# Storing a block's counts in 14 pieces during its own product pass, and moving ScalarE's product copy ahead of its clears

**Trace summary.** The page is one execution under the profiler, slowest core; times in us unless marked ns, Lnnn a source line. Parts: engine busy times, 40 slices in busy tenths (PEclk is TensorE's granted clock), DMA queues, the critical chain, the costliest instruction groups (busy, mean ns, idle before and its releaser), DMA issues.

```text
span 8045.0 us, 106831 instructions
## 1 busy us (share of the span) xinstructions
PE 6020.4 (75%) x32520; PEld 3949.1 (49%) x32520; DVE 5358.9 (67%) x11308; ACT 2437.4 (30%) x2998; POOL 5775.0 (72%) x5857
## 2 busy tenths in 40 slices
PE   5678887777766888888677777777777777777776
PEld 4555555555444555555544444444444444444444
DVE  8998877777755555555376666666666666666666
ACT  2111111111221000000044444444444444444454
POOL 7777666565547777777577777777777777777776
PEclk8899888888888998899788888888888888888888
DMA  4466667777758898898654444444444444444443
GB/s 124 147 203 238 229 227 250 245 251 248 243 197 293 292 311 306 306 321 303 195 168 130 130 128 131 132 132 130 132 133 130 134 134 131 133 135 132 135 132 104
DMA packets 598851, 1523.91 MB, mean 189 GB/s; under 512 B 157137, under 2 KB 290917, under 8 KB 587014
## 3 DMA queue, kind: packets, MB, share of 16 engines
q1 hardware_dynamic: 411075, 1133.17, 41.3%
q0 software_dynamic: 187200, 383.76, 16.2%
HBM read 1374.92 MB, written 141.47 MB: 188 GB/s over the span
## 4 chain that ended last, share of the span: by engine, by line
POOL 37%; issue 12%; DMA 1%; PE 0%; DVE 0%; ACT 0%; POOLq 0%; SPq 0%; DVEq 0%; ACTq 0%
POOL messages_rows L1704 37%; DMA messages_rows<-y_d,src_idx 1%; DVE messages_p_msg L1897 0%; PE messages_p_msg L1782 0%; PE messages_win L1743 0%; PE messages_p_hid L1776 0%; POOLq L1701 0%; ACT messages_gate L1818 0%; DMA messages_sums<-in_message_base 0%; ACT messages_product L1827 0%; ACT L1818 0%; PE messages_win L1544 0%; DVE messages_parts L1891 0%; PE messages_win L1761 0%; DVE messages_piece_stats L1559 0%
## 5 line engine op out<-in xcount | busy, mean ns | idle before, releaser
L1704 POOL DMA_INDIRECT messages_rows<-y_d,src_idx x3125 | 3040.5, 973 | 1002.0 <-issue 947.5
L1110 POOL DMA_INDIRECT sum_x_rows<-in_x,sum_x_edges x1525 | 1567.0, 1028 | 771.0 <-issue 428.1
L1110 POOL DMA_INDIRECT sum_z_rows<-z_d,sum_z_edges x1200 | 1166.2, 972 | 467.2 <-issue 414.7
L1782 PE MATMUL messages_p_msg<-Wm_e,messages_gated 128*128 128x128 f32 x6250 | 1011.5, 328 | 501.7 <-DVE messages_below L1907 501.3
L1782 PEld LDWEIGHTS messages_p_msg<-Wm_e,messages_gated 128*128 128x128 f32 x6250 | 934.7, 237 | 879.6 <-issue 878.4
L1897 DVE TENSOR_TENSOR messages_p_msg<-messages_p_msg,messages_rows 128x1024 f32<-128x1024 f32 x391 | 481.6, 1232 | 1211.3 <-DMA messages_rows<-y_d,src_idx 1026.7
L1212 PE MATMUL sum_x_build<-sum_x_key_hot,sum_x_low_hot 128*128 128x490 bf16 (+2 forms) x2900 | 846.3, 379 | 268.4 <-DVE sum_x_counts L1408 260.4
L1814 ACT ACTIVATE messages_parts<-messages_p_msg 128x1024 bf16<-128x1024 f32 x391 | 400.1, 1023 | 1815.1 <-DVE messages_p_msg L1897 1815.1
L1232 PE MATMUL sum_z_p_loaded<-sum_z_split,sum_z_counts 128*128 128x384 bf16 x2744 | 786.1, 343 | 157.9 <-DMA sum_z_split<-z_parts_d 154.7
L1232 PE MATMUL sum_x_p_prod<-sum_x_split,sum_x_counts 128*128 128x385 bf16 x2744 | 695.7, 348 | 191.0 <-DMA sum_x_split<-x_parts_d 169.0
L1408 DVE SCALAR_TENSOR_TENSOR sum_x_counts<-sum_x_counts,sum_x_build 128x980 f32 (+3 forms) x635 | 647.5, 1020 | 286.4 <-PE sum_x_build L1212 275.8
(11 more groups left out here) (273 smaller groups left out, 9093.4 us busy)
## 6 DMA issues: line engine op xcount, KB each, us to landing
sum_x_split<-x_parts_d SPq DMA_DIRECT2D x392, 675.5 KB
sum_z_split<-z_parts_d SPq DMA_DIRECT2D x392, 675.5 KB
messages_when<-in_edge_weight SPq DMA_DIRECT2D x391, 512.0 KB, 4.0
messages_attr<-in_span_attr SPq DMA_DIRECT2D x391, 256.0 KB
counts_d<-sum_x_counts SPq DMA_DIRECT2D x28, 3136.0 KB
sum_z_counts<-counts_d SPq DMA_DIRECT2D x56, 1568.0 KB
messages_rows<-y_d,src_idx POOLq DMA_INDIRECT x3125
sum_x_rows<-in_x,sum_x_edges POOLq DMA_INDIRECT x1525
```

What stands on the lines that cost most here:

```text
L1110: nc.gpsimd.indirect_dma_start(out=rows[:, s % depth, j, :], out_offset=None, in_=table, in_offset=bass.IndirectOffsetOnAxis(ap=edges[:, b ...
L1704: nc.gpsimd.indirect_dma_start(out=rows[:, g % SPAN_DEPTH, j, :], out_offset=None, in_=d["y"], in_offset=bass.IndirectOffsetOnAxis(ap=src_ ...
L1782: last = nc.tensor.matmul(p_msg[:, j * P:(j + 1) * P], gated[:, g % SPAN_GATEDS, j * P:(j + 1) * P], t.Wm_e[:], start=True, stop=True)
```

**Starting point.**

| | value |
|---|---|
| time before | 8055.47 us (8047.52 to 8071.15) |
| profiled execution | span 8045.0 us |
| PE busy | 6020.4 us, 75% |
| DVE busy | 5358.9 us, 67% |
| ACT busy | 2437.4 us, 30% |
| POOL busy | 5775.0 us, 72% |
| DMA | 1523.91 MB, mean 189 GB/s |
| direct transfers' queue | 411075 packets, 1133.17 MB |
| writes to HBM | 141.47 MB |

**Computes.**

```python
def layer0(x, src, dst):                      # GraphSAGE, twice
    deg = segment_sum(ones, dst)
    mean = lambda h: segment_sum(h[src], dst) / deg
    h = relu(x @ W_self1 + mean(x) @ W_neigh1 + b1)      # hidden 150
    return h @ W_self2 + mean(h) @ W_neigh2 + b2
x = layernorm(x + layer0(x, src, dst))
def layer1(x, src, dst, edge_attr, w):        # one message for each edge
    ef = (relu(edge_attr @ We1 + be1) @ We2 + be2) * sigmoid(w * Wt + bt)
    msg = relu(concat(x[src], ef) @ Wn1 + bn1) @ Wn2 + bn2
    return segment_sum(msg, dst) + x
out = layernorm(x + layer1(x, src, dst, edge_attr, w))
```

**Change tried.** SyncE no longer stores a block's counts as one transfer at the slot in which its pass begins. It stores 14 pieces of 224 KB, each of 7 of the 98 source groups, and each in the slot of the chunk of the table with the same number. The stores are counted by two semaphores, for even and odd blocks, in place of one. A buffer's clear still waits for all stores of its block. On ScalarE the copy of the product comes ahead of the clears of the same slot, and so does it ahead of the copies that split the table at the start.

```diff
+    count_stores = by_slot(last_slot, [(plan.block_end[b] + c * CHUNK * plan.product_by[b][1] // plan.his, (b, c))
+                                       for b in plan.built for c in range(plan.chunks)] if first else [])
...
-        hot_halved, counts_stored = sem("hot_halved"), sem("counts_stored")
+        hot_halved, counts_stored = sem("hot_halved"), [sem("counts_stored0"), sem("counts_stored1")]
...
-                    for b in plan.built:
-                        if plan.block_end[b] == s:
-                            sp.wait_ge(copied, plan.unit_end[b])
-                            sp.dma_start(d["counts"][b], counts_of(b)[:]).then_inc(counts_stored, 16)
...
+                for b, c in count_stores[s]:
+                    if c == 0:
+                        sp.wait_ge(copied, plan.unit_end[b])
+                    own = slice(c * CHUNK, (c + 1) * CHUNK)
+                    sp.dma_start(d["counts"][b, :, own], counts_of(b)[:, own]).then_inc(counts_stored[b % 2], 16)
                 for n in split_loads[s]:
...
@@ ScalarE, clear_counts_of @@
                     if first:
-                        act.wait_ge(counts_stored, 16 * (b - 1))
+                        act.wait_ge(counts_stored[b % 2], 16 * plan.chunks * (b // 2))
...
@@ ScalarE, the slot @@
-                for b, z in clears_at[s]:
-                    clear_counts_of(b, z)
-                if first:
-                    for c, step in splits_at[s]:
-                        if step in (1, 3, 5):
-                            split_table(c, step // 2)
                 for b in copied_at[s]:
                     act.wait_ge(split_used, plan.chunks * (plan.pass_of[b] + 1))
...
+                for b, z in clears_at[s]:
+                    clear_counts_of(b, z)
+                if first:
+                    for c, step in splits_at[s]:
+                        if step in (1, 3, 5):
+                            split_table(c, step // 2)
```

More of the change, by code:

```diff
@@ L1180, in _ @@
                 begin.sync_last(sp)
-                sp.wait_ge(counts_stored, 16 * plan.blocks)
+                for i in range(2):
+                    sp.wait_ge(counts_stored[i], 16 * plan.chunks * len(range(i, plan.blocks, 2)))
         @block.tensor
```

**Estimate beforehand.** TensorE was taken to pace the first stage from 800 us; 114 us off chunk waits and 35 us off product-copy waits make 149 us, three quarters kept: 8055 - 110 = 7945 us, range 7880 to 8020 us.

**Effect.** Change in run time: -1.8%.

The changed kernel takes 7916.2 us (median of 4 runs, 7906.68 to 7917.19) against 8063.31 us before (4 runs, 8047.52 to 8073.81). The ratio is 0.9824, with a 95% interval from 0.9807 to 0.9842: by the ratio 142 us less (127 to 156 us), by the two medians 147 us. The forecast was 7945 us.

The account below looks back on a forecast made before the run.

Parts of the forecast that it names:

- late table chunks: First stage from 800 us: TensorE's 154.0 us of waits for table chunks fall by 114 us, with 40 us staying.
- the late product copy: First stage from 800 us: TensorE's 53.2 us wait in 18 times falls from 3.0 to about 1 us each, 35 us less.
- the queue: SyncE's loads: the 3136 KB store stands ahead of chunks in one queue, taking about 10 us; each 224 KB piece adds under 1 us.
- the quarter given back: First stage: of 149 us idle time removed, part returns as waits for VectorE and chunks; three quarters, about 110 us, stay gained.
- Both terms: TensorE's waits in the first stage for table chunks (114 us less) and the product copy (35 us less), 149 us together.
- nothing happens before 800 us: First stage before 800 us: the waits lie elsewhere, so no effect was expected there.
- The way to the other side: First stage: 392 small stores cost DMA engines more, chunks late, SyncE behind; adds 30 us, 8085 us; chance of slower 0.05.

**Why the prediction was right.**

**The direction, the place and the range were right.** The forecast was that TensorE paces the first stage from 800 us on, that it loses 154 us there to late table chunks and 53 us to the late product copy, and that the change takes most of both away: 7945 us, in a range of 7880 to 8020 us. Measured were 7916 us, 142 us less than before where 110 us were forecast. But the single terms were off in both directions, and that they made up a sum so near is in part luck.

**The main cause is that the store of counts is spread over the pass.** With the pieces alone, and ScalarE's order as before, the kernel took 7951.8 us, 105 us less than before; with ScalarE's order alone it took 8023.2 us, 34 us less. It is the spreading, and not the cutting: the same 14 pieces issued in one slot gave 8051.5 us, a ratio of 0.9998 to the kernel before. As one burst, 3136 KB stand ahead of chunks that TensorE will want while only three buffers are filled, and single waits for them reach 8.8 us in the kernel before; spread, the longest is 3.9 us. The forecast took the queue to be what the chunks wait in. That is part of it: the whole store issued by ScalarE on its own queue gave 7986.3 us, 37 us less than the 8023.2 us in the shared queue, and most of the burst's price stayed (130.9 us of waits for chunks against 157.8 us).

**What the pieces take off was forecast too large.** TensorE's wait for table chunks was to fall by 114 us, with 40 us left. In the stretch from 800 us it fell by 76 us, with 78 us left; over the whole first stage from 169.0 to 78.4 us, by 91 us. What was left out is that with three buffers even the pieces still make chunks late: without the stores (all but the first block's) the wait is 26.6 us, and with all stores, four buffers and shallower gathers it is 15.6 us.

**What the new order on ScalarE takes off was forecast too small.** TensorE's wait for the product copy was to fall by 35 us. It fell by 53 us in the whole stage, from 63.9 to 10.8 us. The remaining wait was put at about 1 us for each of 18 passes; over all 28 passes only 6 such waits are left. The copy is mostly done before TensorE comes to the transposes.

**The two errors cancel, and the quarter given back was about right.** Both terms together were 149 us in the forecast and 144 us as measured over the stage. The forecast then let a quarter come back, 37 us, as waits for VectorE and for chunks. The wait for VectorE's adds grew from 260.4 to 290.9 us, 30.5 us. Of TensorE's other waits, those for gathered rows grew by 7.2 us and those for VectorE's other results by 7.5 us, and those for ScalarE's casts shrank by 5.5 us. That gives back some 40 us and leaves 104 us, where the forecast had 110 us.

**The term that was left out is TensorE's own busy time.** The forecast counted idle time alone and so took the busy time as unchanged. It fell by 35.4 us (1799.7 to 1764.3 us, for the same 11231 matmuls). 104 and 35 us make 139 us, and the first stage became 136.9 us shorter. Without this term the forecast was 27 us short of that.

The busy time fell with a higher granted clock: 0.90 of full speed in place of 0.87 over the stage, and 0.94, 0.93 and 0.95 in place of 0.90, 0.87 and 0.88 in the windows of 400 us from 800 us on. Before it rose, TensorE's longest waits for chunks (up to 8.8 us behind a store) and for the product copy (up to 8.2 us) had gone. The Trainium skill, TensorE: Matmul & The Clock Gate, Part 1, says that a gate sets the array's clock by how busy it has been; the trace agrees in kind, as the mean granted clock rose when the gaps went. The other versions mostly fall in line. With the longest wait for chunks at 9.2 us (one whole store, ScalarE's order changed) the clock from 800 to 2150 us was 0.89, at 5.1 us (two pieces) 0.91, at 3.3 us (seven) 0.93, and at 2.0 us (no stores) 0.94. With four buffers it was 0.92 at a longest wait of 1.7 us, so this wait alone does not set it. That the end of the gaps raised the clock is argued from this; no run held the gaps and changed the clock.

**That nothing happens before 800 us was nearly right.** From 300 to 800 us TensorE ran 2799 matmuls in place of 2758. Its waits for chunks and for the product, 25.7 us up to 800 us, vanish there, and those for VectorE's adds and for gathered rows grow by 14 us.

**The way to the other side did not come.** It was that 392 small stores cost the DMA engines more and make chunks late throughout. That was priced at 30 us. Issued on a queue of their own, where they can be told apart, the pieces took 3.0% of the engines' time with 56448 packets where whole stores took 2.9% with 4032. The Trainium skill, DMA: Bandwidth & Descriptors, Bandwidth, gives the rule to batch transfers to 1 MiB or more for at least three quarters of peak; it stands there under loads that GpSimd issues. Here stores in spread transfers of 448 KB and of 224 KB beat those of 1568 KB and of 3136 KB (7912 and 7916 us against 7959 and 8023 us). The rule is on a transfer's own rate, and no run here measured that; for a store that nobody waits for, what it does to the transfers beside it counted more. The one price of small stores that a trace shows is on the engine that issues them: 14 in a row held SyncE for 9.3 us.

**What to carry to other kernels.**

A large transfer that TensorE never waits for can still cost it time, through the smaller ones behind it. Look for long single waits on a stream, and find what was issued just before them; then spread the large transfer in time over the stretch in which the stream runs, in pieces smaller than one item of the stream (448 KB and 224 KB beside chunks of 675.5 KB here). Cutting without spreading gained nothing, and going from seven to fourteen pieces gained nothing more.

Try the stream's depth as well: a fourth chunk buffer, on top of the spread store and paid for by shallower gathers, took the kernel from 7916 to 7852 us. And when idle gaps of TensorE go away, look at its granted clock too: its busy time can fall beside the gaps themselves, here by 2% (35 of 1800 us), a quarter of the gain.

**What the runs showed of the hardware.**

- Issues on SyncE aren't free when they stand together. A store of one piece takes at least 0.32 us to issue, and one in a row of 14 took 0.66 us on average (9.27 us in all).
- A second queue did not isolate two streams. The whole store on ScalarE's queue left 130.9 us of wait for chunks out of 157.8 us; with 14 spread pieces, ScalarE's queue gave 80.2 us and the shared one 78.4 us.
- The size of the packets of a store hardly changed the DMA engines' time for it: packets of 22.3 KB on average took 2.9% of the span, of 1.6 KB 3.0%.
- For the same instructions TensorE's busy time in the first stage was 1799.7 us at a granted clock of 0.87 and 1764.3 us at 0.90.
